# Fewer filler products at five norms, and the end of a state-space stage with its two halves staggered

### What is the reference?

```python
x = x + cross_attention(layernorm(x), ctx, mask, Wq, Wk, Wv, Wo)      # 8 kv heads, 16 heads
x = x + L0_attn(layernorm(x), ...)
x = x + L0_ffn(layernorm(x), ...)

def L0_attn(x, ...):                     # state-space layer, then 8 experts, top 2, d_ff 2048
    z, xBC, dt = split(rmsnorm(x) @ in_proj_w.T)
    xBC = silu(conv(xBC) + conv_b)
    ys  = scan(step, ...)                # h = h*exp(dt*A) + dt*x*B ; y = h.C, 16 heads of 64
    y   = ys + D * xh                    # [tokens, 1024]
    y   = rmsnorm(y * silu(z), ssm_norm_w)
    h   = y @ out_proj_w.T + x           # [tokens, 512]
    h   = h + moe(rmsnorm(h))
    return h

def L0_ffn(x, ...):                      # attention with 32 heads of 128, then 32 experts and a shared one
    h = rmsnorm(x); x = x + softmax(rope(h @ Wq) @ rope(h @ Wk).T) @ (h @ Wv) @ Wo
    t = rmsnorm(x); return x + routed_experts(t) + shared_expert(t)
```

### Which lines change?

`keep_warm(n, ...)` issues n filler products. Their number goes from 4 to 3 twice at the last cross-attention head, from 4 to 2 behind the transposes of norm 2, from 10 to 7 ahead of those of norm 4 and from 4 to 3 ahead of those of norm 5. The two groups of 2 at norm 3, the 4 behind norm 4's transposes and the 4 behind the state-space products are removed.

At the state-space end the transposes of the first gated half stand ahead of the last head's product, and those of the second half stand between the third and the fourth piece of the first half's projection. VectorE scales the first half's transposes before it makes the second gated half. The mean square of the gated rows moves from VectorE to ScalarE, behind three of its four chunk casts.

```diff
@@ -650,7 +650,7 @@
             keep_warm(3, PS[:, 5, :])
             pe.wait_ge(coT_copied, XKV * 2 - 1)
             x_coT(XKV - 1, 1)
-            keep_warm(4, PS[:, 5, :])
+            keep_warm(3, PS[:, 5, :])
             pe.wait_ge(LO["vo"], XKV)
             pe.wait_ge(H["coT"], 2 * XKV)
             v = [(voh[:, kc * P:(kc + 1) * P], vol[:, kc * P:(kc + 1) * P]) for kc in range(KC)]
@@ -677,7 +677,7 @@
 
             keep_warm(12, PS[:, 1, :])
             to_features(N_BANKS[2], nrm, norm_ready, 3)
-            keep_warm(4, PS[:, 1, :])
+            keep_warm(2, PS[:, 1, :])
             pe.wait_ge(L["vec"], 16)
 
             w0 = [V_BCDT + k * BCDT for k in range(KD)]
@@ -737,6 +737,19 @@
                 for c in range(4):
                     i = nc.tensor.transpose(PS[:, 3 + n, c * P:(c + 1) * P], cact[:, n * 4 + c, :], ident[:])
                 i.then_inc(M["xtok"], 1)
+
+            def m_yT(n):
+                pe.wait_ge(M["yg"], n + 1)
+                for c in range(4):
+                    f = n * 4 + c
+                    i = nc.tensor.transpose(PS[:, 3 + n, c * P:(c + 1) * P], y_sb[:, f * P:(f + 1) * P], ident[:])
+                i.then_inc(M["yT"], 1)
+
+            def m_outp(n, pieces):
+                for c in pieces:
+                    i = mm(PS[:, 5, :], yT[:, n * 4 + c, :], out_sb[:, n, c * D:(c + 1) * D],
+                           start=(n == 0 and c == 0), stop=(n == 1 and c == 3))
+                return i
 
             m_x(0)
             m_x(1)
@@ -760,28 +773,21 @@
                 i = mm(PS[:, 6 + h // 8, (h % 8) * HP:(h % 8 + 1) * HP], mdec[:, h, :], xdt[:, h, :], start=True, stop=True)
                 if h % 8 == 7:
                     i.then_inc(M["y"], 1)
-            keep_warm(4, ACC)
-            for n in range(2):
-                pe.wait_ge(M["yg"], n + 1)
-                for c in range(4):
-                    f = n * 4 + c
-                    i = nc.tensor.transpose(PS[:, 3 + n, c * P:(c + 1) * P], y_sb[:, f * P:(f + 1) * P], ident[:])
-                i.then_inc(M["yT"], 1)
-            for n in range(2):
-                pe.wait_ge(L["out"], 32)
-                pe.wait_ge(M["yTs"], n + 1)
-                for c in range(4):
-                    i = mm(PS[:, 5, :], yT[:, n * 4 + c, :], out_sb[:, n, c * D:(c + 1) * D],
-                           start=(n == 0 and c == 0), stop=(n == 1 and c == 3))
-            i.then_inc(M["outp"], 1)
+                if h == MH - 2:
+                    m_yT(0)
+            pe.wait_ge(L["out"], 32)
+            pe.wait_ge(M["yTs"], 1)
+            m_outp(0, range(3))
+            m_yT(1)
+            m_outp(0, [3])
+            pe.wait_ge(M["yTs"], 2)
+            m_outp(1, range(4)).then_inc(M["outp"], 1)
 
 
 
             mm(ACC, ident[:], xt[:], start=True, stop=False, skip_group_check=True)
-            keep_warm(2, PS[:, 1, :])
             to_features(N_BANKS[3], mid, mid_ready, 2)
             mm(ACC, ident[:], mid[:], start=False, stop=False, skip_group_check=True)
-            keep_warm(2, PS[:, 1, :])
             pe.wait_ge(nT_full, 4)
             for k in range(KD):
                 i = mm(PS[:, 7, 0:E1], nT[:, k, :], vec[:, V_GATE + k * E1:V_GATE + (k + 1) * E1],
@@ -852,9 +858,8 @@
 
 
 
-            keep_warm(10, PS[:, 1, :])
+            keep_warm(7, PS[:, 1, :])
             to_features(N_BANKS[4], nrm, norm_ready, 5)
-            keep_warm(4, PS[:, 1, :])
 
             def a_full(bank, c, first=False):
 
@@ -978,7 +983,7 @@
 
 
 
-            keep_warm(4, PS[:, 1, :])
+            keep_warm(3, PS[:, 1, :])
             to_features(N_BANKS[5], mid, mid_ready, 5)
             pe.wait_ge(nT_full, 8)
             for k in range(KD):
@@ -1254,9 +1259,12 @@
             act.wait_ge(ring_used, KD)
             act_fn(zs[:, 512:1024], PS[:, 2, :], ACT.Silu).then_inc(M["zsilu"], 1)
             nc.scalar.preload_act_table_set("natural_log_exp_and_others")
-            for c in range(C_W1, C_W1 + 4):
+            for c in range(C_W1, C_W1 + 3):
                 chunk_high(c, free=KD)
+            act.wait_ge(M["yg"], 2)
+            act_fn(ysq[:], y_sb[:], ACT.Square, scale=float(DI) ** -0.5, accum_out=ms[:, 1:2]).then_inc(var_ready, 1)
             root(3, rs[:, 3:4], ms[:, 1:2], bias=epsc[:, 0:1])
+            chunk_high(C_W1 + 3, free=KD)
             nT_high(3, 0, 2, nT)
             nT_high(3, 1, 2, nT)
             root(4, rs[:, 2:3], ms[:, 0:1], bias=epsc[:, 0:1])
@@ -1694,13 +1702,10 @@
                 settled(V.tensor_tensor(y_sb[:, h], PS[:, 6 + n, :], xD_[:, n * 8:(n + 1) * 8, :].rearrange("p h d -> p (h d)"),
                                         ALU.add))
                 V.tensor_tensor(y_sb[:, h], y_sb[:, h], zs[:, h], ALU.mult).then_inc(M["yg"], 1)
-            dve.wait_ge(M["yg"], 2)
-            for n in range(2):
                 dve.wait_ge(M["yT"], n + 1)
                 V.tensor_tensor(yT[:, n * 4:(n + 1) * 4, :], PS[:, 3 + n, :].rearrange("p (c t) -> p c t", c=4),
                                 vec[:, V_SSM + n * 4:V_SSM + (n + 1) * 4].rearrange("p (c o) -> p c o", o=1).to_broadcast([P, 4, T]),
                                 ALU.mult).then_inc(M["yTs"], 1)
-            mean_square(y_sb[:], ysq[:], 1)
             for c in range(C_W1, C_W1 + 2):
                 chunk_low(c)
             dve.wait_ge(rstd_ready, 4)
```

### What did one profiled run look like?

The page is one execution under the profiler, slowest core; times in us unless marked ns, Lnnn a source line. Parts: engine busy times, 40 slices in busy tenths (PEclk is TensorE's granted clock), DMA queues, the critical chain, the costliest instruction groups (busy, mean ns, idle before and its releaser), DMA issues.

```text
span 623.3 us, 9380 instructions
## 1 busy us (share of the span) xinstructions
PE 612.3 (98%) x3222; PEld 502.1 (81%) x3222; DVE 514.9 (83%) x734; ACT 417.7 (67%) x547; POOL 11.6 (2%) x24
## 2 busy tenths in 40 slices
PE   8999999999999999999999999999999999999997
PEld 7888999998986788888888888686766788888886
DVE  4776666566798899999999997798757899999996
ACT  4645544555364888888888886466465887877874
POOL 1000000000400000000000000000000000000000
PEclk9999999999999999999999999999999999999999
DMA  8572222201834799999999999675644799999990
GB/s 315 204 304 84 84 84 84 65 19 44 355 150 170 279 364 352 358 350 353 367 344 349 365 351 348 255 282 211 261 135 174 283 358 363 359 370 361 368 357 22
DMA packets 26661, 160.53 MB, mean 258 GB/s; under 512 B 3344, under 2 KB 3472, under 8 KB 10768
## 3 DMA queue, kind: packets, MB, share of 16 engines
q1 hardware_dynamic: 26496, 159.99, 68.8%
q10 hardware_dynamic: 144, 0.26, 0.2%
HBM read 159.97 MB, written 0.26 MB: 257 GB/s over the span
## 4 chain that ended last, share of the span: by engine, by line
PE 88%; DVE 5%; ACT 2%; issue 2%; DMA 2%; SPq 0%; DVEq 0%; ACTq 0%
PE PS L454 22%; PE PS L456 22%; PE PS L455 22%; PE PS L928 4%; PE PS L826 2%; PE PS L542 2%; PE PS L477 2%; PE PS L865 2%; DMA cT<-in_ctxT 1%; PE PS L1003 1%; PE PS L705 1%; PE PS L774 1%; DVE ring_low L1459 1%; PE PS L901 1%; DMA qk_sb<-in_qk 1%
## 5 line engine op out<-in xcount | busy, mean ns | idle before, releaser
L1459 DVE TENSOR_TENSOR ring_low<-ring,high 128x2048 fp32r<-128x2048 f32 (+1 forms) x139 | 280.6, 2019 | 3.6 <-ACT high L1059 3.4
L1059 ACT CAST high<-ring 128x2048 fp32r<-128x2048 f32 (+1 forms) x137 | 232.7, 1703 | 7.6 <-PE PS L819 3.7
L454 PE MATMUL PS<-high,nTl 128*128 128x512 f32 x296 | 122.0, 412 | 0.6 <-DVE ring_low L1459 0.6
L456 PE MATMUL PS<-ring_low,nTh 128*128 128x512 f32 x296 | 116.1, 392 | 0.0
L455 PE MATMUL PS<-high,nTh 128*128 128x512 f32 x296 | 115.7, 391 | 0.0
L454 PE MATMUL PS<-high,hTl 128*128 128x512 f32 x182 | 71.1, 391 | 0.0
L456 PE MATMUL PS<-ring_low,hTh 128*128 128x512 f32 x182 | 71.1, 390 | 0.0
L455 PE MATMUL PS<-high,hTh 128*128 128x512 f32 x182 | 70.8, 389 | 0.0
L456 PEld LDWEIGHTS PS<-ring_low,nTh 128*128 128x128 f32 x296 | 55.6, 188 | 12.4
L454 PEld LDWEIGHTS PS<-high,nTl 128*128 128x128 f32 x296 | 55.7, 188 | 10.6 <-issue 0.5
L455 PEld LDWEIGHTS PS<-high,nTh 128*128 128x128 f32 x296 | 55.9, 189 | 9.7
(11 more groups left out here) (292 smaller groups left out, 998.0 us busy)
## 6 DMA issues: line engine op xcount, KB each, us to landing
ring<-in_w SPq DMA_DIRECT2D x64, 1024.0 KB, 4.8
ring<-in_gu SPq DMA_DIRECT2D x33, 1024.0 KB, 7.2
ring<-in_dn SPq DMA_DIRECT2D x33, 512.0 KB, 7.1
ring<-in_wq SPq DMA_DIRECT2D x8, 1024.0 KB, 4.9
ring<-in_wo SPq DMA_DIRECT2D x8, 1024.0 KB, 4.8
qk_sb<-in_qk SPq DMA_DIRECT2D x8, 640.0 KB, 3.9
vo_sb<-in_vo SPq DMA_DIRECT2D x8, 640.0 KB, 3.8
ring<-in_in_w SPq DMA_DIRECT2D x4, 1024.0 KB, 8.6
```

The lines of the kernel that those rows point to most:

```text
L454: mm(dst, sl, mh, start=start, stop=False, **kw)
L456: return mm(dst, sh, ml, start=False, stop=stop, **kw)
L1059: nc.scalar.copy(high[:, c % HIGHS, 0:n], ring[:, c % SLOTS, 0:n]).then_inc(hi_ready, 1)
L1459: return V.tensor_tensor(dst, src, hi.bitcast(F32), ALU.subtract)
```

### How fast was the old version?

| | |
|---|---|
| time, median of 3 | 624.04 us |
| profiled execution, its own time | 625.02 us |
| span in the profile | 623.3 us |
| TensorE matmul busy | 612.3 us, 98% |
| VectorE busy | 514.9 us, 83% |
| ScalarE busy | 417.7 us, 67% |
| granted TensorE clock | 1.0 of full speed |
| chain that ended last | TensorE 88%, VectorE 5%, ScalarE 2%, issue 2%, DMA 2% |
| DMA | 160.53 MB, mean 258 GB/s |

### Did it help?

Change in run time: -0.34%.

The kernel after takes 621.74 us (median of 6 runs, 621.53 to 622.37), the one before 624.15 us beside it (623.62 to 625.09): a ratio of 0.9966, 95% interval 0.9957 to 0.9976, so 1.5 to 2.7 us faster.

What follows compares the result with a forecast made beforehand. TensorE was taken to bound the kernel, with fillers that outlast their waits as lost time; 0.44 + 0.4 + 0.2 + 1.1 + 0.2 = 2.3 us, a little perhaps absorbed, gave 621.9 us, range 620.9 to 623.2.

Steps and rivals of the forecast that it cites:

- Norm 2, forecast 0.4 us: Behind norm 2's transposes: two fillers fewer give 0.4 us.
- the doubt that VectorE's chain to the decay weights might absorb some: Behind norm 2: a little of the gain may be absorbed, as VectorE's chain to the decay weights runs beside TensorE.
- Norm 4, forecast 1.1 us: At norm 4: transposes start 0.4 to 0.6 us earlier, projection at about 393.5 instead of 394.60, a gain of 1.1 us.
- The last head, forecast 0.44 us: Last cross-attention head: both filler groups end after their operand is there, so taking out two fillers gains 0.44 us.
- The state-space end and norm 3, forecast 0.2 us: Projection starts about 1 us earlier, residual sum 0.3 us later behind VectorE; without fillers, features still come 0.2 us earlier.
- Norm 5, forecast 0.2 us: At norm 5: the smaller filler count gives 0.2 us.
- The feared fall of the clock: Behind a norm: idle gaps lower the granted clock for some microseconds; with the late residual sum about 626 us; slower 0.04.

### Why the prediction held as a whole, and where its terms were off

The main cause of the gain is the one that the prediction named: filler products that outlast the wait they cover are time on the path, and taking them out gives it back. With the smaller filler counts alone, and the state-space end left as it was, the kernel took 622.17 us against 623.85, and its trace shows 1.62 us of the full change's 1.82, read from the last cross-attention head to the end. The state-space end rearranged alone took 623.39 against 623.85, which the timing can't tell from no change. Its trace is 0.72 us shorter, but 0.43 of that is the same gain at norm 3 that the filler counts bring by themselves; on top of them the rearranged end adds 0.20.

The forecast of 621.9 us lay close to the 621.74 measured, and that is in part luck. Its sum of 2.3 us is 0.5 above the 1.8 of the traces, with terms that were off both ways: 0.9 us too much at the last head and norm 4, 0.4 too little at norms 3 and 5. The timing, which allows 1.5 to 2.7 us, can't choose between the two sums.

- **Norm 2, forecast 0.4 us: right.** The stretch from its statistics to the first gated sum went from 23.37 to 22.93 us, and the doubt that VectorE's chain to the decay weights might absorb some did not come true.
- **Norm 4, forecast 1.1 us: mechanism right, size off.** Its stretch went from 10.23 to 9.61 us, and with its fillers alone put back it was 10.23 again. The forecast took the projection's start before from the chain (394.60) and expected it at 393.5 after, as soon as the first features are there. The timeline has the projection's first weight load at 394.32 before and 391.91 after, that is 3.25 and 2.63 us after the statistics: a gain of 0.62 us. So 0.28 us of the miss is a start read too late, from a chain that goes by TensorE's modelled ends. The other 0.2 us is the way to the projection after the change, 2.63 us behind the statistics where the forecast had 2.4. The lines are below the list. The Trainium skill, Perfetto Trace Analysis, section "Tensor Engine Instruction (MATMUL, LD_WEIGHTS)", says that the profiler estimates a TensorE end and doesn't observe it; by that, starts are the better landmarks, as here.
- **The last head, forecast 0.44 us: wrong.** The step that failed is the one that takes filler time saved on TensorE as time by which the next stage starts sooner. TensorE's last products of the head did start sooner, though by 0.27 us and not 0.44 (161.24 before and 159.99 after, 4.36 and 4.09 us behind the head's second scaled half). But VectorE has a subtraction for an input chunk between the head's last operand and norm 2's statistics. It started 0.10 us earlier after the second scaled half and ran 0.11 us longer (2.02 instead of 1.91 us), so the stretch to the statistics was 5.33 us against 5.32; with the two fillers put back into the kernel after, 5.32. With that subtraction moved away the statistics came 0.59 us sooner. It ended 1.07 us after the end of GpSimd's second subtraction whether it started early or late: that one ended at 161.20 before and at 160.23 after, VectorE's at 162.27 and 161.30. Apart from GpSimd's, VectorE's took 1.22 us. The Trainium skill, SBUF — State Buffer, section "Who interferes with whom", says that a VectorE instruction with two SBUF inputs contends with a GpSimd instruction that reads SBUF, and that the pair of ports they share is an exclusive lock. The trace agrees: VectorE's instruction stretched to 2.02 us, and the one of GpSimd's four that was issued during it to 2.24 us beside 1.27 to 1.29.
- **The state-space end and norm 3, forecast 0.2 us, measured 0.37: mechanism right, size off.** That the 1.0 us by which the projection starts earlier would be lost in VectorE's queue was right: the residual sum came later against the gated sum, behind two chunk subtractions of 4.48 us and no longer behind TensorE. It came 0.07 us later (11.30 against 11.23), where 0.3 was forecast. With one of the two put into VectorE's 2.11 us wait for the second half's transposes, the sum came 0.46 us sooner. The 0.44 us at norm 3 (1.45 to 1.01) came from the fillers ahead of its transposes, and would have come without the rearranged end: 1.02 with the fillers gone alone. The two fillers behind those transposes cost nothing that the traces show.
- **Norm 5, forecast 0.2 us, measured 0.45.** One filler fewer brought the features 0.16 us sooner after the sum (1.12 to 0.96), as forecast. The other 0.3 us, which the forecast didn't have, came also with all four fillers left in and only the state-space end rearranged (8.90 against 9.20): VectorE sat idle 0.24 us ahead of the low parts of the features instead of 0.60. It is not ScalarE's cast, the operand waited for, that came sooner: with the filler counts alone changed the cast started 1.41 us after the sum, as in after, and the low parts followed it by 0.90 us instead of 0.54. The shorter idle time goes with the changed program of VectorE and ScalarE at the state-space end, since the two kernels with the old program have 0.59 and 0.60, and the six others 0.23 or 0.24. What in the program does it was not tried and stays open.
- **The feared fall of the clock did not come.** The granted TensorE clock is 1.0 in after as in before, also over norm 4, where no filler follows the transposes any more.

The lines at norm 4, before and then after: statistics, and the projection's first weight load.

```profile
391.07 0.70 DVE L1427 BATCH_NORM_STATS2 bnst<-PS 128x6 f32<-128x512 f32 x1 [1.99 <-PE PS L819]
394.32 0.30 PEld L865 LDWEIGHTS PS<-ring,nT 128*128 128x128 f32 x2
```

```profile
389.28 0.70 DVE L1435 BATCH_NORM_STATS2 bnst<-PS 128x6 f32<-128x512 f32 x1 [1.98 <-PE PS L825]
391.91 0.30 PEld L870 LDWEIGHTS PS<-ring,nT 128*128 128x128 f32 x2 [0.43 <-issue]
```

The head's last products, before and then after:

```profile
161.24 0.62 PE L674 MATMUL PS<-voh,oTl 128*128 128x512 f32 x2
```

```profile
159.99 0.62 PE L674 MATMUL PS<-voh,oTl 128*128 128x512 f32 x2
```

And the low parts of the features at norm 5, before, with the filler counts alone changed, and after:

```profile
474.91 0.76 DVE L1455 TENSOR_TENSOR nTl<-nT,nTh 128x256 fp32r<-128x256 f32 x2 [0.60 <-ACT nTh L1080]
```

```profile
471.75 0.76 DVE L1452 TENSOR_TENSOR nTl<-nT,nTh 128x256 fp32r<-128x256 f32 x2 [0.59 <-ACT nTh L1077]
```

```profile
471.99 0.77 DVE L1463 TENSOR_TENSOR nTl<-nT,nTh 128x256 fp32r<-128x256 f32 x2 [0.24 <-ACT nTh L1085]
```

### What carries over to other kernels?

A filler product is free only while the wait behind it lasts longer: compare where the fillers end, by the start of the next weight load, with where the awaited operand is ready, at each place by itself, and cut to that. Before counting a gain on TensorE, look at what else the next stage's first engine has queued ahead of its first operation; at both the last head and the state-space end chunk subtractions on VectorE took the gain back. When one engine's new order makes another wait (2.11 us here), put that engine's independent work into the wait, not behind it; one chunk subtraction moved so brought 0.46 us in the trace.

### What did the runs show of the hardware that was not expected?

VectorE and GpSimd hold each other up when both subtract from SBUF: a 128x1024 subtraction took 1.91 to 2.02 us beside GpSimd and 1.22 apart, and GpSimd's 128x512 took up to 2.25 us instead of 1.28. At this place an earlier start of VectorE's bought nothing, as its end followed that of GpSimd's instruction by 1.07 us either way.

The profiled execution of before started its last head's second half 0.98 us later than that of after, with identical instructions up to there; it started at 156.88 us there and between 155.35 and 155.96 us in the other seven profiles. A difference of two spans has to be cut at landmarks before it is given to a change.
